# Waiting points for GpSimd inside the second scatter and before each gather of the second layer

### What does this kernel compute?

```python
h = relu(layernorm(x));  x = x + layer0(h, edges)   # layer 0: messages from h[src], summed at dst,
                                                    # then a tensor product of each node with its sum
h = relu(layernorm(x));  x = x + layer1(h, edges)   # layer 1: messages as below, summed, then linear

# layer 1, for each edge
out_s = (xs[src] * es) @ W_ss + (sum over d of xv[src] * ev) @ W_vv
out_v = xs[src] * ev @ W_sv + xv[src] * es @ W_vs
message = concat(out_s, out_v) * sigmoid(edge_attr_16 @ W_rad.T + b_rad)
agg = segment_sum(message, edge_index[1])
```

### Which lines change?

Inside each piece of the second scatter (`load` is true for that one alone) GpSimd waits ahead of its DMAs 4, 9 and 13 until the DMAs of this piece so far have landed, and then increments `pool_go`. In the second layer the gathers of pair q wait, beside the wait on the slot, until the gate products of pair q - 3 are done.

```diff
+RESTS = (4, 9, 13)
@@ scatter(l, load), one(j, h)
                     pool.wait_ge(piece[l][h], (j + 1) * 32)
                     pool.sem_inc(pool_go, 1)
                     for k in range(CH):
+                        if load and k in RESTS:
+                            pool.wait_ge(sent[l][h], 16 * k + j * (16 * CH))
+                            pool.sem_inc(pool_go, 1)
                         nc.gpsimd.indirect_dma_start(
                             out=eD[l], out_offset=bass.IndirectOffsetOnAxis(ap=spos[:, h, k:k + 1], axis=0),
                             in_=srec[:, h, k * r:(k + 1) * r], in_offset=None).then_inc(sent[l][h], 16)
@@ gather1(it, s)
                 at_least(pool, v_add, q - TSLOTS + 1)
+                at_least(pool, gate_mm, q - 2)
                 pool.sem_inc(pool_go, 1)
                 for c in range(4):
                     rows_of(tD, tb[:, s % TSLOTS, c, :], rw1[:, s, c, 0:1], row_in[1][s % TSLOTS])
```

### What did one profiled run look like?

How to read it: one execution, slowest core, us unless ns; L and a number is a source line. 1 busy time by engine, 2 the same in 40 slices (tenths; PEclk the granted TensorE clock), 3 DMA queues, 4 the chain that set the end, 5 groups by cost and what they waited for, 6 DMA issues and landing times.

```text
span 6146.9 us, 56344 instructions
## 1 busy us (share of the span) xinstructions
PE 3232.5 (53%) x14794; PEld 2040.2 (33%) x14794; DVE 3371.0 (55%) x5316; ACT 1571.7 (26%) x5020; POOL 3365.5 (55%) x3420
## 2 busy tenths in 40 slices
PE   0010000057667766555565656888865656555558
PEld 0010000022222222244343434666644444344345
DVE  9930024644444444355454546999965656555553
ACT  0000000023333333211111212333334444444442
POOL 1777777756666666677777772000025555555551
PEclk9955555578888888777677767999977888888886
DMA  4010100043333333511011110000024444444452
GB/s 166 9 35 7 22 6 7 11 78 91 93 90 91 93 92 92 64 35 27 25 27 27 27 27 12 10 10 9 10 64 117 118 119 116 116 117 109 118 117 50
DMA packets 341989, 377.32 MB, mean 61 GB/s; under 512 B 211574, under 2 KB 261944, under 8 KB 341560
## 3 DMA queue, kind: packets, MB, share of 16 engines
q0 software_dynamic: 153760, 303.39, 19.7%
q1 hardware_dynamic: 163528, 52.18, 3.9%
q10 hardware_dynamic: 24656, 21.24, 1.0%
HBM read 322.46 MB, written 54.11 MB: 61 GB/s over the span
## 4 chain that ended last, share of the span: by engine, by line
PE 30%; another core or an unknown queue 29%; DVE 18%; issue 14%; ACT 5%; DVEq 1%; DMA 1%; ACTq 0%; SPq 0%; POOL 0%; POOLq 0%
PE ps L1324 6%; PE ps L1139 6%; PE ps L1094 4%; DVE acc L525 4%; PE ps L1230 3%; ACT acc L1051 3%; PE ps L1210 2%; DVE acc L530 2%; PE ps L1304 2%; DVE acc L496 2%; DVE acc L613 2%; DVE acc L528 2%; DVE room L596 1%; DVE acc L740 1%
## 5 line engine op out<-in xcount | busy, mean ns | idle before, releaser
L401 POOL DMA_INDIRECT sorted<-srec,spos x1564 | 1643.4, 1051 | 616.0 <-issue 483.7
L422 POOL DMA_INDIRECT acc<-t_rows,acc x880 | 836.3, 950 | 1444.7 <-DMA acc<-sorted 801.7
L1139 PE MATMUL ps<-room 128*128 128x512 f32 x1760 | 908.0, 677 | 968.4 <-DVE room L596 905.9
L422 POOL DMA_INDIRECT room<-h_rows,rw x880 | 833.1, 947 | 497.5 <-issue 305.6
L1139 PEld LDWEIGHTS ps<-room 128*128 128x128 f32 x1760 | 369.0, 218 | 1506.8 <-DVE room L596 953.2
L1324 PE MATMUL ps<-ws,acc 128*128 128x448 f32 x880 | 486.7, 685 | 598.7 <-ACT acc L1060 510.3
L613 DVE TENSOR_TENSOR acc<-acc,ps 128x512 f32 x440 | 301.5, 685 | 643.1 <-remote 380.7
L1094 PE MATMUL ps<-cst,room 128*128 128x128 f32 x1862 | 345.1, 317 | 387.2 <-ACT room L937 92.8
L841 DVE TENSOR_TENSOR acc<-acc,ps 128x768 f32<-128x768 f32 x220 | 209.6, 953 | 475.8 <-ACT rwz L1038 369.5
L1324 PEld LDWEIGHTS ps<-ws,acc 128*128 128x128 f32 x880 | 178.9, 226 | 749.9 <-ACT acc L1060 543.1
L1094 PEld LDWEIGHTS ps<-cst,room 128*128 128x128 f32 x1862 | 229.5, 158 | 542.6 <-issue 340.6
(11 more groups left out here) (155 smaller groups left out, 5096.3 us busy)
## 6 DMA issues: line engine op xcount, KB each, us to landing
sorted<-srec,spos POOLq DMA_INDIRECT x1564
sorted<-acc ACTq DMA_DIRECT2D x1, 14080.0 KB, 51.0
room<-h_rows,rw POOLq DMA_INDIRECT x880
acc<-sorted SPq DMA_DIRECT2D x44, 320.0 KB
acc<-t_rows,acc POOLq DMA_INDIRECT x880
srec<-in_rec POOLq DMA_DIRECT2D x46, 272.0 KB
t_rows<-base SPq DMA_DIRECT2D x49, 176.0 KB
acc<-in_x SPq DMA_DIRECT2D x1, 3920.0 KB, 62.0
```

The lines of the kernel that those rows point to most:

```text
L401: nc.gpsimd.indirect_dma_start(out=eD[l], out_offset=bass.IndirectOffsetOnAxis(ap=spos[:, h, k:k + 1], axis=0), in_=srec[:, h, k * r:(k + ...
L422: nc.gpsimd.indirect_dma_start(out=dst, out_offset=None, in_=table, in_offset=bass.IndirectOffsetOnAxis(ap=idx, axis=0)).then_inc(done, 16)
L1139: last = t.matmul(ps[:, 2 * (s % 2) + w, :], oh[:, s % 2, 2 * w + cc, :], xu[:, t5, 2 * w + cc, 3 * V:XU], start=(cc == 0), stop=(cc == 1))
```

### What were the times without the change?

| | |
|---|---|
| time, median of 3 runs | 6119.19 us (6117.97 to 6145.37) |
| the profiled execution's own time | 6149.1 us, span 6146.9 us |
| busy: TensorE, VectorE, ScalarE, GpSimd | 3232.5, 3371.0, 1571.7, 3365.5 us |
| TensorE's granted clock, 3000 to 3600 us | 0.71 |
| TensorE's granted clock, 4200 to 4400 us | 0.96 |
| second layer's gathers: first and last start | 4544.4 and 6024.8 us |

### Did it help?

New time over old: 0.9341, so faster.

The changed kernel took 5718.04 us (median of 10 runs, 5670.3 to 5758.72), the kernel before 6125.66 us in runs beside it (10 runs): the ratio is 0.9341, with a 95% interval of 0.9301 to 0.938. Ratios here are taken from runs in the faster of the chip's two states alone, so they are not exactly the quotients of the medians. That is some 408 us less, where about 340 us had been forecast.

What follows compares the result with a forecast made beforehand. The prediction took the chain of TensorE, ScalarE and VectorE, slowed by GpSimd's scatter, to set the node stage's end. Savings of about 300 us there and 40 us in the second layer gave 5780 us, range 5620 to 5960 us.

Steps and rivals of the forecast that it cites:

- the scatter slows the chain by holding hand-overs: Node stage: hand-overs come late while GpSimd issues DMAs back to back; a block takes 54.5 us, afterwards 27.3 us.
- pauses: Second scatter: 138 added stops of GpSimd let held hand-overs through, each costing about 1.82 us, 250 us in all.
- the scatter would stay inside the stage: Node stage: the scatter grows from 1193 to about 1440 us and still ends before the stage does.
- The size of the node stage's gain: Node stage: a block of 34 us during the scatter, 1630 us instead of 1933, saving about 300 us.
- The second layer: Second layer: the gathers' wait stops bursts running back to back; 0.2 us less to a pair of 6.73 us, 40 us.
- The way to slower: Pauses release little and a second-layer pair goes to 8 us, costing 280 us, about 6390 us; slower had chance 0.06.

### Why was the prediction right?

**The main cause.** The rests, GpSimd's three waits inside each piece of 17 DMAs of the second scatter, bring nearly the whole gain: alone they gave 0.9381 of the time before (0.9342 to 0.9419), both parts together 0.9341 and, in a later series of runs, 0.9304. While GpSimd issues one indirect DMA behind the other, many of TensorE's semaphore increments come late, and so the engines that wait for its products stand still: in 1000 us of the kernel before 128 of TensorE's 449 recorded increments came over 3 us late, and none of the 669 of ScalarE and VectorE. Of the 47 that were over 8 us late 37 came only as the run of DMAs ended. A rest inside the piece ends that run after four or five DMAs instead of seventeen; with the rests 2 of 809 were over 3 us late. The time from one node block to the next, while the scatter ran, fell from 52.9 to 31.0 us, and the stage from its first store of finished rows to its last from 1822.8 to 1469.6 us; the first store came another 76 us earlier.

**That the scatter slows the chain by holding hand-overs, not by taking a share of something.** The prediction read this from one wait of ScalarE of 10.62 us on a finished product, and it held: in that wait TensorE's increment came 10.18 us after the product's end. What the prediction did not see is that TensorE's increments alone are late. The trace of a kernel without rests shows ScalarE 13.01 us without work, its last nearly 7 us after TensorE had finished what it waited for, until 0.6 us after the last DMA of the piece; TensorE and VectorE stood still as well. Three stops in a row at the end of each piece, with the run of seventeen DMAs left whole, gave GpSimd a longer scatter than the rests did (1511 against 1478 us), and yet a block took 40.1 us and the stage, from first store to last, was no shorter than without any stop (1738.7 against 1735.5 us). A sum shows why. A piece without rests takes 1207 / 46 = 26.2 us, in which the chain did 26.2 x 27.3 / 45.4 = 15.8 us of work, 27.3 us being a block when nothing is scattered. With the stops at the end a piece took 32.9 us and the chain did 22.4 us of work: the stops gave it about their own length and no more. With the rests inside a piece took 32.1 us and the chain did 28.3 us. By this sum the 6 us between the two come from where GpSimd stops, not from how long. The stops at the end were small copies and the wait for them, in a single run, so not quite the same stops.

**That it is the stop, and not the increment, that lets them through.** The prediction spoke of pauses; the change also increments a semaphore at each of them. With the increments alone a block took 46.7 us and the kernel, in one run, 6033.35 us, beside 6029.52 us before and 5965.87 us with the gathers' wait alone, which it kept: no gain. One rest to a piece instead of three gave 33.3 us a block and 0.9534 of the time (0.9464 to 0.9604), so the first cut through the run does most. A rest both keeps GpSimd still and lets its DMAs land, and no run separates the two; in the hold of 13.01 us ScalarE went on 1.2 us before GpSimd's wait for the landing ended, but in the kernel before 47 of the 74 increments that came at the end of a run came after that wait.

**That the scatter would stay inside the stage.** The 138 rests cost GpSimd 285 us where 250 had been taken, and the scatter 1478 us where 1440 had. It ended at 4022.6 us, before the last store of the node stage at 4106.0 us, so nothing waited for its end.

**The size of the node stage's gain.** The prediction took a block of 34 us and a saving of about 300 us. It was 31.0 us, and the second layer's gathers began 430 us earlier in the profile of the changed kernel than in that of the kernel before. Part of that is the one profile of before: in the later runs a block without rests took 45.4 us, not 52.9, and the gathers began 347 us earlier with the rests alone than with the wait on the gate products alone (4082.6 against 4429.9 us). The term was taken some 50 to 130 us too small. One share of it the prediction did not look at: TensorE's granted clock between 2700 and 3700 us rose from 0.71 to 0.92 of the higher of its two levels, 2.4 GHz, and its busy time for a block fell from 30.2 us (571.65 us for 18.9 blocks) to 24.5 us (792.26 us for 32.3 blocks). So at most 5.7 of the 21.9 us by which a block became shorter are faster products. In the same stretch the clock was 0.75 with the gathers' wait alone and with the increments alone, 0.80 with the stops at the end, 0.89 with one rest and 0.93 to 0.94 with three: it is higher the less TensorE stands still, so the faster products look like a consequence of the holds that ended, which was not tried by itself.

**The second layer.** The prediction gave the wait of the gathers on the gate products 40 us. The profile of the changed kernel seemed to deny it (1496.7 us for the gathers, 1480.4 before), but the wait alone gave 0.9901 of the time (0.9862 to 0.9939), 64 us by the medians, and gathers of 1417.7 us. In the trace of the wait alone ScalarE's waits without a releaser sum up to 176 us in the 800 us from 4600 to 5400 us, and to 232 us in the kernel before. TensorE's increments over 3 us late, in 800 us that begin 100 us after the first gather, were 59 and 62 in the two traces without this wait and 24 to 55 in the six with it. Whether the wait still gives all of its 64 us once the rests are there, the times leave open, and how it acts was not tried further.

**The way to slower** was that pauses of 2 us release little and that a pair of the second layer goes to 8 us, 280 us more (from 6119 us that is 6399 us, not the 6390 that was written). Neither came: the pauses released most of what was held, and a pair took 6.80 us at most (1496.7 / 220).

What stays open is which part of the chip holds TensorE's increments, and why some came through while the DMAs still ran. The Trainium skill's page "SBUF — State Buffer" ("Who interferes with whom") states that VectorE and GpSimd share one pair of ports under an exclusive lock, and that TensorE and ScalarE share theirs with nobody. The traces do not show that lock as the cause: VectorE's instruction that ends a block takes 284 ns with the scatter and 286 without, and the late increments are TensorE's, not VectorE's.

### What carries over to other kernels?

An engine off the critical path that issues many indirect DMAs without a break can slow a chain of short steps on the other engines: here GpSimd's run held TensorE's hand-overs. Its share of busy time doesn't tell so. Look for long waits without a releaser that end where its run of DMAs ends. If that engine has time to spare, let it wait every few DMAs until what it has issued has landed. In this kernel longer stops at the end of the run did not shorten the stage, and an increment without a wait did not either.

### What did the runs show of the hardware?

- While GpSimd runs indirect DMAs back to back, a hand-over from TensorE can be late by more than 10 us: ScalarE waited 13.01 us, of which nearly 7 us came after TensorE had finished, and TensorE and VectorE came to a stop behind it. Increments of ScalarE and VectorE were not late: none of 669 by more than 0.03 us, where 128 of TensorE's 449 were by over 3 us.
- Not every hand-over is held. Within the same run of seventeen DMAs ScalarE took up several products, the last at 3028.62 and 3029.39 us, before the next was held, and a block took 45.4 us, not the length of a whole piece for each of its many steps. Nor does every hold last to the end of the run: in the kernel before 54 of the 128 increments that were over 3 us late came while the piece's DMAs still ran.
- GpSimd's increment of a semaphore between two of its scatter DMAs let nothing through that could be measured (46.7 us a block with three of them to a piece, 45.4 without); three stops of about 2 us did (31.0 us).
- Single profiles of the same stage differ by much: a block under an unbroken scatter took 52.9 us in one profile and 45.4 and 46.7 us in two others. Why, the runs do not show.
